# Four probability tiles in place of two in windowed attention, and another order of the kernel's head

## The chip, the core and the metric

The kernel runs on one core of a Trainium2 chip. The metric is device time in microseconds (us) from one launch to its end; a run of the kernel before is given as the median of three.

## What is computed

The input is 16 images of 3 channels, 256 x 256. Each goes through three steps, and `h` (256 rows of 256 numbers per image) is what is returned.

```python
def reference(x, scharr, w_qkv, w_out, sim, gates, q_proj, k_proj, v_proj, o_proj):
    h = tok(x, scharr)                                   # edges
    h = h + attn(layernorm(h), w_qkv, w_out)             # windowed attention
    h = h + ffn(layernorm(h), sim, gates, q_proj, k_proj, v_proj, o_proj)
    return h

# tok: gray = weighted sum of the channels; two 3x3 Scharr filters; sum of the absolute values / 2
# attn: rms_norm, qkv = xn @ w_qkv.T, 16 heads of 64, rotary embedding of q and k,
#       scores masked to q_pos - k_pos in 0..64, softmax, @ v, @ w_out.T
# ffn: 16 experts of width 128: router with thresholds, softmax over the active experts,
#      q, k, v as weighted sums over the experts, attention over the 256 rows of an image, output by experts
```

## The kernel before

Each engine has its own program, written out by hand, and engines meet by semaphores alone; nothing is scheduled by a tool, and each queue runs in the order in which its code is written. The work has two stages over the 16 images: attention with the edges (to about 835 us) and then the experts. Only the first is touched here.

**Names.** Matrix products are made in three passes of high and low parts (`w_hi`, `w_lo`, `x_hi`, `x_lo`), so ScalarE copies the high part of each weight chunk and VectorE subtracts it to get the low part. A *group* is four heads, so an image has four groups `g`; a *pair* `p` is two tiles of a group's softmax, so an image has eight, `2g` (the even one) and `2g + 1` (the odd one). `prob` holds the exponentials of a pair, `masked` the masked scores.

**The loop.** The body for image `n` (`body(n, edges, load)` on every engine; images 1 to 12 in a hardware loop, 0, 13 and 14 written out, 15 in `last_body`) overlaps three images: attention of image `n`, projections of image `n + 1`, edges of image `n + 2`, and the loading of image `n + 3`. In one group TensorE does, in this order: `attend` of the group before (L1207, needs `prob_t` copied), `scores` of the next group (L1178), `project_qk` of image `n + 1` (L1148), `transpose_p` of the even pair (L1200), `project_v` (L1161), `transpose_p` of the odd pair, `project_out` (L1226). In the first group `convolve(n + 2)` (L1115) stands between the two transposes, in the fourth `transpose_x(n + 2)` (L1130).

ScalarE's part of a group: `split_o` and `values`, `exponent` of the even next pair (L796 to L803), `transposed` (L805, copies the transposed probabilities out of PSUM into `prob_t`), `exponent` of the odd next pair, `transposed` again; then `edge_size` (the absolute values `abs_e`, first group), `gray_red` (second group), and `split_x` (fourth group, ahead of the second `transposed`). The exponentials of pair `p` write `prob[p % 2]`, so they wait until pair `p - 2` has been transposed:

```python
act.wait_ge(max_done, PAIRS * n + p + 1)
positive(act, t_done, PAIRS * n + p - 1)
for b in range(BLOCKS):
    last = nc.scalar.activation(prob[:, p % 2, b, :], masked[:, p % 2, b, :], ACT.Exp,
```

VectorE masks the scores (`mask_scores`, L954), takes the row maximum (`row_max`, L961), multiplies for the rotary embedding (`rotate`, L945 and L947), and takes reciprocals of the row sums (`inverse_total`, L967). In single groups it also makes layer statistics, `layer_norm` (L930, writes `xn`), the other two parts of the gray image (L894, L900) and `x_lo` (L937). GpSimd adds the two products of a rotation (L704) and multiplies `prob` by the reciprocals (`normalise`, L709); an add waits until the copies of two groups earlier have left its buffer `rotated`. SP issues those copies (eight DMAs a group, L622, from `rotated` into `qk`), two copies of values, and in the third group the store of the gray image (L598) and the load of its shifted strips `stack` (L608), which the convolution of that image reads one image later.

**The head.** Before the loop, image 0 is prepared up to its first scores and images 1 and 2 up to their edges. The 12 weight chunks are loaded through five raw slots that lie in the space of `qk`; SP issues the first copy into `qk` only when all 12 are split. GpSimd's queue issues the gray stores and stack loads of images 0 to 2.

## Time and profile before

| | |
|---|---|
| median of three runs | 1626.22 us (1624.48 to 1635.06) |
| the profiled execution | 1631.65 us |
| span of its instructions | 1630.0 us |
| mean granted TensorE clock | 0.976 of full speed |
| busy in the span: TensorE matmul, weight load | 88%, 81% |
| busy in the span: VectorE, ScalarE, GpSimd | 70%, 29%, 25% |

The profile was taken from one execution that is 5.4 us above the median. Times in rows count from the start of the span. Matmuls are pipelined and their ends are modelled: the next one may start before the end that a row shows. "Idle" in brackets is the time in which the engine did nothing ahead of the row, with what released it.

### The profile page before, as it was taken

What the parts mean: (1) busy time and instruction counts of PE and PEld (TensorE: products, weight loads), DVE (VectorE), ACT (ScalarE), POOL (GpSimd) and SP (SyncE); (2) the same over time, 40 slices, a digit from 0 to 9 for tenths busy, and PEclk for the clock granted to TensorE, in tenths of its full rate; (3) what the DMA queues carried; (4) which work ended last, traced back from release to release, by engine and by line L of the source; (5) the groups of instructions that cost most, each with busy time, mean ns of one, the idle gap of its engine ahead of it and who ended that gap; (6) DMA issues with size and microseconds to landing.
All of it is one profiled execution on the core that took longest, in us unless ns stands there. A gap on an engine that the chain in (4) does not pass through costs nothing.

```text
span 1630.0 us, 34172 instructions
## 1 busy us (share of the span) xinstructions
PE 1431.7 (88%) x11780; PEld 1315.8 (81%) x11780; DVE 1137.0 (70%) x2700; ACT 467.5 (29%) x1554; POOL 404.6 (25%) x376
## 2 busy tenths in 40 slices
PE   3678888888888878888799999999999999999996
PEld 2567777777777777777689999999999999999994
DVE  4555656666656666565688788887788887788874
ACT  2245545454444544544631100001100000110000
POOL 2434434444444444444320000000000000000000
PEclk9789999999999999999979999999999999999997
DMA  6434444423434442342430000000000000000000
GB/s 210 93 83 107 101 107 98 105 67 89 105 96 111 96 104 63 89 94 56 122 104 27 7 7 0 6 6 6 6 6 4 3 6 6 6 6 6 0 7 13
DMA packets 87959, 90.99 MB, mean 56 GB/s; under 512 B 13248, under 2 KB 82339, under 8 KB 87915
## 3 DMA queue, kind: packets, MB, share of 16 engines
q1 hardware_dynamic: 72779, 70.17, 17.6%
q10 hardware_dynamic: 12544, 12.58, 2.9%
q0 software_dynamic: 2592, 7.65, 1.7%
q8 instruction: 27, 0.44, 0.1%
q14 instruction: 17, 0.14, 0.0%
HBM read 39.99 MB, written 8.43 MB: 30 GB/s over the span
## 4 chain that ended last, share of the span: by engine, by line
PE 75%; ACT 14%; issue 4%; DMA 3%; DVE 2%; POOL 1%; SPq 1%; ACTq 1%; DVEq 0%; POOLq 0%
PE bank L1535 33%; PE bank L1144 12%; PE bank L1580 11%; ACT prob L800 9%; PE bank L1220 4%; PE bank L1204 4%; PE bank L1195 4%; ACT prob_t L808 3%; PE bank L1126 2%; DMA stack<-padded 2%; PE bank L1568 1%; ACT abs_e L781 1%; PE bank L1553 1%; PE bank L464 1%; DMA padded<-gray 1%
## 5 line engine op out<-in xcount | busy, mean ns | idle before, releaser
L1535 PE MATMUL bank<-me,mx_hi 128*128 128x384 f32 x2048 | 532.6, 341 | 0.0
L1535 PEld LDWEIGHTS bank<-me,mx_hi 128*128 128x128 f32 x2048 | 370.4, 188 | 20.8 <-DVE mx_lo L445 0.3
L1418 DVE SCALAR_TENSOR_TENSOR part<-bank,share,part 128x384 f32<-128x384 f32 x448 | 276.1, 617 | 111.1 <-PE bank L1535 97.7
L1535 PE MATMUL bank<-me,mx_lo 128*128 128x384 f32 x1024 | 345.0, 337 | 0.0
L800 ACT ACTIVATE prob<-masked,neg_max 128x128 f32<-128x128 f32 x512 | 199.3, 391 | 285.0 <-PE bank L1204 282.8
L704 POOL TENSOR_TENSOR rotated<-own_part,other_part 128x512 f32<-128x512 f32 x128 | 164.1, 1283 | 378.8 <-DVE other_part L947 361.2
L1461 DVE SCALAR_TENSOR_TENSOR out_part<-bank,share_n,out_part 128x256 f32<-128x256 f32 x448 | 193.8, 478 | 16.3 <-PE bank L1580 11.9
L1535 PEld LDWEIGHTS bank<-me,mx_lo 128*128 128x128 f32 x1024 | 192.5, 188 | 0.0
L1338 POOL TENSOR_TENSOR work<-out_part 128x512 f32<-128x512 f32 x16 | 20.5, 1284 | 593.5 <-DVE out_part L1461 593.5
L1144 PE MATMUL bank<-x_hi,w_hi 128*128 128x256 f32 x512 | 153.7, 300 | 7.3 <-DVE other_part L947 5.8
L1220 PE MATMUL bank<-prob_t,v 128*64 128x128 f32 (+1 forms) x1024 | 76.6, 263 | 91.9 <-ACT prob_t L808 32.8
L709 POOL TENSOR_TENSOR prob<-prob,inv_total 128x512 f32<-128x512 f32 x128 | 135.7, 1060 | 55.8 <-DVE inv_total L967 55.5
L1144 PE MATMUL bank<-x_lo,w_hi 128*128 128x256 f32 x512 | 146.3, 286 | 0.0
L1144 PE MATMUL bank<-x_hi,w_lo 128*128 128x256 f32 x512 | 146.2, 285 | 0.0
L967 DVE RECIPROCAL inv_total<-total 128x4 f32<-128x4 f32 x128 | 22.8, 178 | 172.5 <-ACT prob L800 172.5
L1220 PEld LDWEIGHTS bank<-prob_t,v 128*64 128x64 f32 x1024 | 53.1, 144 | 104.1 <-issue 66.1
L971 DVE TENSOR_TENSOR o_lo<-bank,o_hi 128x512 fp32r<-128x512 f32 x64 | 44.3, 692 | 107.2 <-ACT o_hi L813 107.2
L1144 PEld LDWEIGHTS bank<-x_hi,w_hi 128*128 128x128 f32 x512 | 98.9, 193 | 21.0 <-issue 18.3
L1204 PE MATMUL bank<-ident,prob 128*128 128x128 f32 x512 | 80.8, 281 | 38.8 <-ACT prob_t L808 37.9
L1580 PE MATMUL bank<-mo_hi,mo_t_hi 128*128 128x512 f32 x256 | 104.9, 410 | 2.0 <-DVE out_part L1461 1.1
L1204 PEld LDWEIGHTS bank<-ident,prob 128*128 128x128 f32 x512 | 57.7, 142 | 60.4 <-issue 48.2
L1349 ACT ACTIVATE active<-gated 128x32 f32<-128x32 f32 x16 | 3.7, 230 | 350.8 <-DVE gated L540 350.8
(148 smaller groups left out, 2869.7 us busy)
## 6 DMA issues: line engine op xcount, KB each, us to landing
qk<-rotated SPq DMA_DIRECT2D x512, 64.0 KB, 2.1
x_in<-in_x ACTq DMA_DIRECT2D x16, 768.0 KB, 6.9
stack<-padded SPq DMA_DIRECT2D x39, 288.0 KB
v_cross<-v SPq DMA_DIRECT2D x128, 64.0 KB, 2.0
out<-work POOLq DMA_DIRECT2D x16, 256.0 KB, 2.6
work<-in_w_moe SPq DMA_DIRECT2D x9, 384.0 KB, 4.1
padded<-gray SPq DMA_DIRECT2D x13, 258.0 KB, 2.7
qk<-in_w_qkv SPq DMA_DIRECT2D x8, 384.0 KB, 6.6
```

Of the source, the lines that this page charges most:

```text
L704: nc.gpsimd.tensor_tensor(rotated[:, g % 2, which, :, :], own_part[:, which, :, :], other_part[:, which, :, :], ALU.add).then_inc(rope_add, 1)
L709: nc.gpsimd.tensor_tensor(prob[:, p % 2, :, :], prob[:, p % 2, :, :], inv_total[:, p % 2, :].unsqueeze(2).to_broadcast([P, BLOCKS, KEYS]), ...
L800: last = nc.scalar.activation(prob[:, p % 2, b, :], masked[:, p % 2, b, :], ACT.Exp, bias=neg_max[:, p % 2, b:b + 1], accum_out=total[:, p ...
L808: nc.scalar.activation(prob_t[:, p % 2, :, :], prob_bank[:, :].rearrange("p (b c) -> p b c", b=BLOCKS), ACT.Copy).then_inc(pt_evac, 1)
L1144: last = nc.tensor.matmul(dst, stationary[s](k), moving[m](k), start=(i == 0), stop=(i == len(passes) - 1), **flags)
L1195: last = nc.tensor.matmul(scores_banks(n, g)[head][WINDOW * part:WINDOW * (part + 1), to:to + KEYS], qk[rows, at, 0, WINDOW * b:WINDOW * ( ...
L1204: last = nc.tensor.transpose(prob_bank[:, b * P:(b + 1) * P], prob[:, p % 2, b, :], ident[:, :])
L1220: last = nc.tensor.matmul(o_bank[HEAD_DIM * head:HEAD_DIM * (head + 1), to:to + WINDOW * count], vals, prob_t[:, head, TT * pair + first / ...
L1418: nc.vector.scalar_tensor_tensor(out=(qkv if e == EXPERTS - 1 else part)[:, t, :], in0=src, scalar=by, in1=part[:, t, :], op0=ALU.mult, op ...
L1461: ins = nc.vector.scalar_tensor_tensor(out=out_part[:, i, t:t + 1, :], in0=src, scalar=share_n[:, t, e:e + 1], in1=before, op0=ALU.mult, o ...
L1535: last = nc.tensor.matmul(dst, s[:, ct, t * P:(t + 1) * P], w[:, e, ct, :], start=(n == 0), stop=(n == 3 * CT - 1))
L1580: last = nc.tensor.matmul(down_bank[j % 2][:, :], s[:, t * P:(t + 1) * P], w[:, e:e + 2, :], start=(i == 0), stop=(i == 2))
```

## The change

`prob` has four tiles, used by `p % 4`, and the exponentials of pair `p` wait for the transposes of pair `p - 4` in place of `p - 2`. On TensorE the odd `transpose_p` comes ahead of `convolve` and of `transpose_x`. On ScalarE `split_x` comes behind the last copy. On VectorE both rotations come ahead of both reciprocals, and `gray_green` moves from the second group to the third. On GpSimd both adds come ahead of both normalisations. In the head, the raw slots lie in `masked`, `prob`, `prob_t` and the upper half of `qk`; all five are loaded at once; ScalarE issues the first gray store and stack load; the copies of groups 0 and 1 no longer wait for the weights; the chunks are split in another order between the other work, the convolution of image 1 comes one group later, and the third gray store goes out before the last rotations.

```diff
-        prob = a("prob", [P, 2, BLOCKS, KEYS])
+        prob = a("prob", [P, 4, BLOCKS, KEYS])
...
-        raw_slot = [qk_space[:, i * GROUP_COLS:(i + 1) * GROUP_COLS] for i in range(RAW_SLOTS)]
+        raw_slot = [space.rearrange("p a b c -> p (a b c)")[:, 0:GROUP_COLS]
+                    for space in (masked[:, :, :, :], prob[:, :, :, :], prob_t[:, :, :, :],
+                                  qk[:, 4:6, :, :], qk[:, 6:8, :, :])]
...
-            load_chunk(2)
+            for n in range(2, RAW_SLOTS):
+                load_chunk(n)
             sp.wait_ge(*loaded_stack(0))
-            load_chunk(3)
             sp.dma_start(rope_t[:, 1, :, :], rope).then_inc(rope_loaded, 16)
...
-            sp.wait_ge(w_hi_ready, CHUNKS)
-            sp.wait_ge(w_lo_ready, CHUNKS)
             for g in range(GROUPS):
+                if g == 2:
+                    sp.wait_ge(w_hi_ready, CHUNKS)
+                    sp.wait_ge(w_lo_ready, CHUNKS)
                 move_rotated(0, g)
...
-            store_gray(pool, 0, first_stored)
-            pool.wait_ge(borders_stored, 32)
-            load_stack(pool, 0, first_loaded)
...
                 if g == 1:
+                    store_gray(pool, 2, first_stored)
                     add_edges(1)
                     inverse_root(1)
-                if g == 2:
-                    store_gray(pool, 2, first_stored)
                     load_stack(pool, 2, first_loaded)
...
                     for which in range(2):
                         rotate(n + 1, g, which)
+                    for which in range(2):
                         normalise(n, 2 * g + 2 + which)
...
             def exponent(n, p):
                 act.wait_ge(max_done, PAIRS * n + p + 1)
-                positive(act, t_done, PAIRS * n + p - 1)
+                positive(act, t_done, PAIRS * n + p - 3)
...
-                    last = nc.scalar.activation(prob[:, p % 2, b, :], masked[:, p % 2, b, :], ACT.Exp,
+                    last = nc.scalar.activation(prob[:, p % 4, b, :], masked[:, p % 2, b, :], ACT.Exp,
...
+            weights_high(0)
+            weights_high(1)
+            act.wait_ge(borders_zero, 1)
+            store_gray(act, 0, zero_stored)
+            weights_high(2)
+            act.wait_ge(borders_stored, 32)
+            load_stack(act, 0, zero_loaded)
...
                     exponent(n, 2 * g + 3)
-                    if edges and g == GROUPS - 1:
-                        split_x(n + 2)
                     transposed(n, 2 * g + 1)
                     if edges and g == 0:
                         edge_size(n + 2, (0, 1))
+                    if edges and g == GROUPS - 1:
+                        split_x(n + 2)
...
                     rotate(n + 1, g, 0)
+                    rotate(n + 1, g, 1)
                     inverse_total(n, 2 * g + 2)
-                    rotate(n + 1, g, 1)
-                    inverse_total(n, 2 * g + 3)
                     if edges and g == 1:
...
-                    if load and g == 1:
+                    if load and g == 2:
                         gray_green(n + 3)
+                    inverse_total(n, 2 * g + 3)
                     if load and g == 2:
                         gray_blue(n + 3)
...
-                if g == 1:
+                if g == 2:
                     convolve(1)
...
                     transpose_p(n, 2 * g)
                     for t in range(TT):
                         project_v(n + 1, g, t)
+                    transpose_p(n, 2 * g + 1)
                     if edges and g == 0:
                         convolve(n + 2)
                     if edges and g == GROUPS - 1:
                         transpose_x(n + 2)
-                    transpose_p(n, 2 * g + 1)
                     if g:
                         project_out(n, g - 1)
```

TensorE in the loop's body, first group, from the last matmuls of `project_v` on; `prob` with `ident` are the transposes of the odd pair, `stack` is the convolution, `wo` is `project_out`. Before:

```order
L1144 MATMUL bank<-w_hi,x_hi 128x256
L1144 MATMUL bank<-w_lo,x_hi 128x256
L1144 MATMUL bank<-w_hi,x_lo 128x256
L1126 MATMUL bank<-stack,band 32x512 x8
L1204 MATMUL bank<-ident,prob 128x128 x4
L1236 MATMUL bank<-wo_hi,o_hi 128x256
L1236 MATMUL bank<-wo_lo,o_hi 128x256
```

The same place in the changed kernel, where line numbers are 16 higher:

```order
L1160 MATMUL bank<-w_hi,x_hi 128x256
L1160 MATMUL bank<-w_lo,x_hi 128x256
L1160 MATMUL bank<-w_hi,x_lo 128x256
L1220 MATMUL bank<-ident,prob 128x128 x4
L1142 MATMUL bank<-stack,band 32x512 x8
L1252 MATMUL bank<-wo_hi,o_hi 128x256
L1252 MATMUL bank<-wo_lo,o_hi 128x256
```

The transposes have moved ahead of the convolution; nothing else has moved there.

GpSimd in the loop's body, first group; `rotated` is an add of a rotation, `prob` a normalisation. Before:

```order
L704 TENSOR_TENSOR rotated<-own_part,other_part 128x512
L708 ISA
L709 TENSOR_TENSOR prob<-prob,inv_total 128x512
L698 REGISTER_ALU
L704 TENSOR_TENSOR rotated<-own_part,other_part 128x512
L708 REGISTER_ALU
L709 TENSOR_TENSOR prob<-prob,inv_total 128x512
```

After:

```order
L707 TENSOR_TENSOR rotated<-own_part,other_part 128x512
L701 REGISTER_ALU
L707 TENSOR_TENSOR rotated<-own_part,other_part 128x512
L711 ISA
L712 TENSOR_TENSOR prob<-prob,inv_total 128x512
L711 REGISTER_ALU
L712 TENSOR_TENSOR prob<-prob,inv_total 128x512
```

The second add has moved ahead of the first normalisation.

ScalarE at the start of the head, from the first gray part on; `w_hi` are the weight chunks' high parts and what they are read from is the raw slot. Before:

```order
L773 ACTIVATE gray<-x_in 128x2x256
L822 ACTIVATE w_hi<-qk 128x768 x3
L767 DMA x_in<-in_x 128x6x256
L781 ACTIVATE abs_e<-bank 128x512
L773 ACTIVATE gray<-x_in 128x2x256
```

After:

```order
L773 ACTIVATE gray<-x_in 128x2x256
L822 ACTIVATE w_hi<-masked 128x768
L822 ACTIVATE w_hi<-prob 128x768
L601 DMA padded<-gray 128x2x258
L822 ACTIVATE w_hi<-prob_t 128x768
L611 DMA stack<-padded 36x8x256 x3
L822 ACTIVATE w_hi<-qk 128x768 x2
L767 DMA x_in<-in_x 128x6x256
L781 ACTIVATE abs_e<-bank 128x512
```

The store of the first gray image and the load of its stack now stand on this queue, between the first weight chunks, and two more chunks ahead of the load of the next image.

## Rows read from the trace of the kernel before

**Rows 1.** Waits, whole run: engine, line, releaser: total us, times, longest

```profile
ACT prob L800 <- PE bank L1204: 282.8, 120, 5.7
...
POOL rotated L704 <- DMA qk<-rotated: 15.3, 2, 8.4
```

**Rows 2.** Chain of waits, 287.5 to 336.5 us: start us, us, what

```profile
288.09 3.04 PE bank L1144 x24
...
291.66 0.24 ACT prob L800
...
293.31 0.49 ACT prob_t L808
...
299.09 3.04 PE bank L1144 x24
```

**Rows 3.** Timeline of TensorE around four waits: start us, us, [idle before <- releaser]

```profile
293.94 0.63 PE L1204 MATMUL bank<-ident,prob 128*128 128x128 f32 x4 [0.95 <-ACT prob_t L808]
...
296.94 0.44 PE L1220 MATMUL bank<-prob_t,v 128*64 128x128 f32 x4 [0.96 <-ACT prob_t L808]
...
320.22 0.44 PE L1220 MATMUL bank<-prob_t,v 128*64 128x128 f32 x4 [2.20 <-DVE x_lo L937]
...
333.18 0.69 PE L1220 MATMUL bank<-prob_t,v 128*64 128x128 f32 x4 [2.04 <-ACT abs_e L781]
```

**Rows 4.** Chain of waits, whole run, longest pieces

```profile
65.55 2.01 DMA qk<-rotated
...
86.29 2.69 PE bank L1126 x16
...
97.15 3.28 PE bank L1144 x24
...
131.72 3.05 PE bank L1144 x24
...
327.27 1.85 PE bank L1126 x16
...
704.31 3.05 PE bank L1144 x24
...
784.04 3.04 PE bank L1144 x24
```

**Rows 5.** Timeline of VectorE, second to fourth group of an image

```profile
289.04 0.69 DVE L961 TENSOR_REDUCE neg_max<-masked 128x4 f32<-128x512 f32 x1
...
307.44 1.45 DVE L930 TENSOR_SCALAR xn<-h_all,moments,rstd 128x256 f32 x2
...
318.85 0.69 DVE L937 TENSOR_TENSOR x_lo<-bank,x_hi 128x512 fp32r<-128x512 f32 x1 [0.30 <-ACT x_hi L787]
```

**Rows 6.** GpSimd's two lines in the loop: duration ns min/median/max

```profile
L704 POOL TENSOR_TENSOR rotated<-own_part,other_part x128: 1259/1282/1666, 40.1 to 790.8; 128x512 f32<-128x512 f32 x128
L709 POOL TENSOR_TENSOR prob<-prob,inv_total x128: 1033/1040/1664, 78.3 to 822.9; 128x512 f32<-128x512 f32 x128
```

**Rows 7.** VectorE's L1047 and L930 (ns min/median/max), and GpSimd beside the longest

```profile
L1047 DVE TENSOR_TENSOR w_lo<-qk,w_hi x8: 948/952/3558, 9.4 to 39.9; 128x768 fp32r<-128x768 f32 x8
L1047 DVE TENSOR_TENSOR wo_lo<-qk,wo_hi x4: 681/682/692, 53.5 to 60.1; 128x512 fp32r<-128x512 f32 x4
...
L930 DVE TENSOR_SCALAR xn<-h_all,moments,rstd x32: 400/406/1132, 29.3 to 736.7; 128x256 f32 x24, 128x256 f32<-128x256 f32 x8
...
40.12 2.54 POOL L704 TENSOR_TENSOR rotated<-own_part,other_part 128x512 f32<-128x512 f32 x2
```

**Rows 8.** SP's stack load, and a window: us, busy by engine, clock, DMA share, GB/s

```profile
312.31 1.22 SPq L608 DMA_DIRECT2D stack<-padded  x3
...
325.00:326.00 1.00, 1.00 (x11) 1.00 (x10) 1.00 (x3) 0.11 (x1) 0.00 (x0) 1.00 0.59 136
```

**Rows 9.** The head: convolutions from 75 to 100 us (busy, mean ns | idle before), GpSimd's stack issues

```profile
L1126 PE MATMUL bank<-stack,band 108*32 108x512 f32 x16 | 2.7, 797 | 2.6 <-DMA stack<-padded 2.6
...
L608 POOL DMA_DIRECT2D stack<-padded x9: 666/682/732, 13.4 to 75.2; - x9
```

More of the change, by code:

```diff
@@ L581, in stored_gray @@
             if isinstance(f, int) and f < FIRST:
-                return first_stored, 16 * (f + 1)
+                return (first_stored, 16 * f) if f else (zero_stored, 16)
             return gray_stored, 16 * (f - FIRST + 1)
@@ L586, in loaded_stack @@
             if isinstance(f, int) and f < FIRST:
-                return first_loaded, 16 * TAPS * (f + 1)
+                return (first_loaded, 16 * TAPS * f) if f else (zero_loaded, 16 * TAPS)
             return stack_loaded, 16 * TAPS * (f - FIRST + 1)
@@ L817, in _, with weights_high @@
             gray_red(0)
-            for n in range(CHUNKS):
+            def weights_high(n):
                 act.wait_ge(raw_loaded[n % RAW_SLOTS], 16 * (n // RAW_SLOTS + 1))
@@ L822, in _ @@
                 nc.scalar.activation(hi, slot, ACT.Copy).then_inc(w_hi_ready, 1)
-                if n == 2:
-                    act.wait_ge(*loaded_stack(0))
-                    load_image(1)
-                    edge_size(0, (0,))
-                    gray_red(1)
-                    split_x(0)
-                    load_image(2)
-                if n == 3:
-                    act.wait_ge(rope_loaded, 16)
-                    nc.scalar.activation(rope_t[:, 0, :, :], rope_t[:, 1, :, :], ACT.Copy,
-                                         scale=float(HEAD_DIM) ** -0.5).then_inc(rope_scaled, 1)
-                if n == 7:
-                    values(0, 0)
-                    edge_size(1, (0, 1))
-                    gray_red(2)
+            weights_high(0)
[5 more added lines that the diff above has]
+            load_stack(act, 0, zero_loaded)
+            weights_high(3)
+            weights_high(4)
+            act.wait_ge(*loaded_stack(0))
+            load_image(1)
+            edge_size(0, (0,))
+            gray_red(1)
+            split_x(0)
+            load_image(2)
+            act.wait_ge(rope_loaded, 16)
+            nc.scalar.activation(rope_t[:, 0, :, :], rope_t[:, 1, :, :], ACT.Copy,
+                                 scale=float(HEAD_DIM) ** -0.5).then_inc(rope_scaled, 1)
+            for n in range(RAW_SLOTS, CT * GROUPS):
+                weights_high(n)
+            values(0, 0)
+            gray_red(2)
+            weights_high(8)
+            weights_high(9)
             values(0, 1)
+            weights_high(10)
+            weights_high(11)
             values(0, 2)
+            edge_size(1, (0, 1))
+            values(0, 3)
             split_x(1)
-            values(0, 3)
             exponent(0, 0)
@@ L1043, in _, with weights_low @@
             gray_blue(0)
-            for n in range(CHUNKS):
+            def weights_low(n):
                 dve.wait_ge(w_hi_ready, n + 1)
@@ L1047, in _ @@
                 nc.vector.tensor_tensor(lo, slot, hi.bitcast(F32), ALU.subtract).then_inc(w_lo_ready, 1)
-                if n == 2:
-                    second_edges(0)
-                    layer_stats(0)
-                    layer_moments(0)
-                    layer_norm(0)
-                    gray_green(1)
-                    gray_blue(1)
-                    split_x(0)
-                if n == 4:
-                    dve.wait_ge(rope_scaled, 1)
-                    rotate(0, 0, 0)
-                if n == 5:
-                    rotate(0, 0, 1)
-                if n == 7:
-                    rotate(0, 1, 0)
-                if n == 8:
-                    rotate(0, 1, 1)
-                if n == 9:
-                    layer_stats(1)
-                    layer_moments(1)
-            for g in range(2, GROUPS):
-                rotate(0, g, 0)
-                if g == 2:
-                    layer_norm(1)
-                    gray_green(2)
-                rotate(0, g, 1)
-                if g == 2:
-                    gray_blue(2)
+            for n in range(RAW_SLOTS):
+                weights_low(n)
+            second_edges(0)
+            layer_stats(0)
+            layer_moments(0)
+            layer_norm(0)
+            gray_green(1)
+            gray_blue(1)
+            split_x(0)
+            weights_low(5)
+            dve.wait_ge(rope_scaled, 1)
+            rotate(0, 0, 0)
+            rotate(0, 0, 1)
+            weights_low(6)
+            weights_low(7)
+            rotate(0, 1, 0)
+            rotate(0, 1, 1)
+            weights_low(8)
+            gray_green(2)
+            weights_low(9)
+            rotate(0, 2, 0)
+            gray_blue(2)
+            rotate(0, 2, 1)
+            weights_low(10)
+            weights_low(11)
+            layer_stats(1)
+            layer_moments(1)
+            rotate(0, 3, 0)
+            layer_norm(1)
+            rotate(0, 3, 1)
             dve.wait_ge(mask_loaded, 16)
@@ L1203, in transpose_p @@
                 for b in range(BLOCKS):
[L1204 removed]
+                    last = nc.tensor.transpose(prob_bank[:, b * P:(b + 1) * P], prob[:, p % 4, b, :], ident[:, :])
                 last.then_inc(t_done, 1)
```

9 lines of the change are left out of this document (4 added, 5 removed).

## The prediction

> **What bounds the kernel now.** I read three views in turn: the list of waits, the chain of waits through one image, and the timelines of the engines around the waits that this chain crosses. The attention stage runs to about 835 us; the expert stage behind it is not edited, so only the first half is in question. The list of waits gives the first hint: ScalarE, in line 800 (the exponentials), waited 282.8 us in 120 waits for TensorE's line 1204, the transposes of the probabilities [rows 1]. ScalarE's idle time would be free if nobody waited for ScalarE. The chain shows that TensorE does [rows 2]. In one group of four heads (288.09 to 299.09, 11.00 us) it goes: projections, transposes of the even tile, four exponentials (from 291.66, as soon as the transposes are over), the copy of the transposes (293.31), transposes of the odd tile, again exponentials and a copy, attention, scores. The exponentials of the next tile write the buffer that the transposes have just freed, and the copy that TensorE waits for stands behind them on ScalarE.
>
> TensorE pays 0.95 us at the odd transposes and 0.96 at the attention [rows 3]. So a group holds 11.00 - 1.91 = 9.1 us of work by the modelled ends. By starts it is less: 24 matmuls in 3.04 us [rows 2] are one per 0.13 us, while a matmul's modelled end lies 0.28 behind its start, so each wait hides about 0.15 more and the work is 8.8. I take 8.9. Two groups of an image cost more. In the fourth, attention of the next image waits 2.20 us for x_lo; in the first, 2.04 us for abs_e, the convolution's absolute values [rows 3], and there the matmuls behind the wait run long.
>
> The image period is the distance of the starts at 131.72 and 704.31, twelve images: 572.59/12 = 47.72 us [rows 4].
>
> **The change in the loop.** Times are from the start T of a group's projections.
>
> *Exponentials.* With four tiles, the even exponentials wait only for the row maxima. In this group the first maximum runs 289.04 to 289.73, T+1.65 [rows 5]; four exponentials take 1.6 (291.66 to 293.25, [rows 2]), so they end at T+3.3. Even transposes end at T+3.5 (291.6), the copy at 4.15 (0.6 long as an estimate from its 0.49 in the chain). TensorE reaches the odd transposes at 4.8: no wait, 0.6 spare. Odd exponentials 4.1 to 5.7, copy to 6.3, seen by TensorE at 6.4 (as before: copy's 0.49 over at 293.80, transposes at 293.94, [rows 2, 3]); it gets to the attention at 6.7: no wait, 0.3 spare. So 1.9 to 2.2 us per group go, and TensorE's own work is late next. VectorE's ten to thirteen instructions of up to 0.7 us [rows 5] and GpSimd's 4.6 (two adds, two normalisations, [rows 6]) fit into 8.9.
>
> *Normalise behind both rotations on GpSimd, and both reciprocals behind both rotations on VectorE.* VectorE ends the second rotation at about T+6.0 (T+5.4 without the residual), GpSimd's add of it ends at 7.25; two normalisations of 1.04 and adds of 1.28 [rows 6] put the second normalisation's end at T+9.4. They are needed at T+8.9+3.0 and +4.8: over 2 us spare, priced at nothing. Uncovered, it would delay the next transposes one for one.
>
> *First group: convolution behind the odd transposes.* The convolution ends at T+7.05 (1.85 us long, [rows 4]), abs_e takes 1.0 beside project_out, attention can start about T+8.4; TensorE arrives at 8.55. The 2.04 goes; the group is 8.9+1.85 = 10.75.
>
> *Fourth group: transpose_x behind the odd transposes, split_x behind the copy.* x_hi ends at T+6.85, x_lo (0.69) at 7.55, and TensorE resumes 0.67 later, as it does before (x_lo ends 319.54, TensorE resumes 320.22, [rows 3, 5]); it arrives at 7.1, so 1.1 of the wait stays.
>
> *Third group: layer_norm, gray_green, the odd reciprocal and gray_blue, beside GpSimd.* Here I add a cost. One w_lo subtraction took 3.56 us where its median is 0.95, and it ran until GpSimd's two adds of 40.12 to 42.66 were over; xn's pair took 1.45 us (two at 0.41 by the median) beside a normalisation [rows 5, 7]. So VectorE instructions of this kind (two inputs from SBUF, or xn) lose to a busy GpSimd. After the change xn comes at T+5.5, when GpSimd has an add and a normalisation back to back until 7.7; then come xn 0.75, gray_green 0.65, the reciprocal, gray_blue 0.6: ends T+9.9 where 8.5 was needed. VectorE enters the fourth group 1.4 late; the odd copy and x_lo are late by about 1.05, so x_lo ends at 8.6, TensorE resumes at 9.27, and with attention and scores (2.1) the group is 11.35. Bounds: nothing (10.3), or 2.5 (one w_lo excess, 3.56-0.95).
>
> The Trainium skill (page "SBUF — State Buffer", section "Who interferes with whom") says that a VectorE instruction with two SBUF inputs contends with a GpSimd instruction that reads SBUF, and that whichever issues second blocks fully. By that rule the order chosen here costs time in the third group; the rows on w_lo and xn agree. Without it the image would be 1.05 us shorter.
>
> *SP and the DMAs.* gray_done comes at T+9.9 of the third group, somewhat earlier than before (xn's pair alone ended at T+9.8, [rows 5]); the next convolution stands about 25 us after that T where it was 28 (299.09 to 327.27). Before, the load was issued at 312.31 and the DMAs' busy share fell to 0.59 in the microsecond from 325 on [rows 8]: at most 13.7 us for everything together. Load issue (T+12.7) plus 13.7 is T+26.4, the convolution at 8.9+11.35+4.8+0.4 = T+25.5. Since that burst also holds the later copies and an image load, the stack itself lands earlier; I price this at 0, with 0.9 as the upper bound.
>
> Image: 8.9+8.9+11.35+10.75 = 39.9 us, 7.8 less than 47.72; twelve images 93.8. Image 0 from its second group, 97.15 to 131.72 [rows 4]: 34.57 becomes 29.15, 5.4. Images 13 and 14 up to the last group's start (704.31 to 784.04, 79.7): 13 has no gray work in the third group and no loop end, 38.35; 14 has three plain groups, 26.7; 65.05 in all, 14.7. The last group feeds DMAs that set the tail: 1. Sum 115.
>
> **The head.** Now the copies of the rotated heads wait for the last wo_lo, which starts at 60.1 and lasts 0.69 [rows 7]; the last of the copies lands at 67.56 [rows 4], and the third rotation waited for it. With the raw slots outside of the first two groups' qk, this 6.8 us leaves the path. The third stack landed only just before 86.29, when TensorE had ended its projections 2.6 earlier: it waited that long for the DMA [rows 9]. From that convolution's start to the next group's at 97.15 it took 10.9 us, with matmuls at the lower clock (the convolution 2.69, in the loop 1.85, [rows 4]) and with exponentials, copy and abs_e one behind the other after it. With the odd transposes ahead this is 1.85 + 1.0 + 0.3 for abs_e + 2.1 = 5.3, so 5.6 go. About 2 go because the first gray store and stack load leave GpSimd's queue, whose stack issues took 0.68 us each [rows 9] for three, and ScalarE's I take as SP's, well under it. Against it: two more weight chunks are loaded beside the first gray store. Sum 6.8+2.6+5.6+2 = 17. Bounds: -3 (the first load lengthens by the 2.6 that the third one was late, nothing else gained) and 25 (as much again as the 7.5 from 60.1 to 67.56, if the copies and stack loads of all later images move up with it).
>
> Total 115+17 = 132. The profiled execution took 1631.65 us (span 1630.0), so 1499.6; it was 5.4 above the median 1626.22 of the three runs. From the median: 1494.
>
> **The rivals.**
> 1. *The wait moves instead of going* (0.15). The spare times of 0.3 and 0.6 us are small; if ScalarE comes 0.7 late in each group, four groups give 2.8 an image, over 14 images 39 us: 1533. For it: only one maximum in advance of each exponential. Against it: ScalarE's work in a group (two times four exponentials, four copies) is 5.2 of 8.9 us.
> 2. *The head gives nothing* (0.10): 1626-115 = 1511, or 1514 with the lower bound. For it: its DMAs were already saturated.
> 3. *No lock between VectorE and GpSimd* (part of the forecast): 13 images by 1.05, 1480.
> 4. *The change doesn't do what it says* (0.03): the exponentials stand in the same place of ScalarE's order, only their wait is weaker. If the maxima were late, nothing would come of the loop and 1609 (the head alone) would remain, at the edge of what can be told from no change. Against it: a maximum at T+1.65 when transposes end at T+3.55.
> 5. *Slower* (0.02): both normalisations now stand behind both adds on GpSimd, and the add of a group waits until copies of two groups earlier have left its buffer. The longest such wait was 8.4 us [rows 1], in the head. The saturated stretch now meets a shorter image: if the adds of the first and second groups both pay it, an image pays 16.8, 9.0 more than the 7.8 gained: 12 x 9.0 less 17 and 21 (the rest) is 70 over: 1696. It decides beyond 9 us an image. Against it: the list has only two such waits in the whole run, and by the schedule above the copies land some 3 us before they are needed (an estimate).
>
> **How the numbers follow.** Forecast with its small variants 0.70, the rivals 0.15, 0.10, 0.03, 0.02. The range takes the head's upper bound together with no lock at the low end (1494-13-8 = 1473, and some for 8.8 instead of 8.9) and rival 1 at the high end: 1468 to 1535. A measurement of this kernel can tell about 1% from no change; faster by more than that has 0.95 (forecast, rivals 1 and 2), within 1% 0.03, slower 0.02.
>
> **What would show it.** In the changed profile: starts of the loop's first projections 39 to 41 us apart; ScalarE's exponentials no longer released by TensorE's transposes; no idle at the odd transposes; one wait for x_lo of 1 to 2.5 us per image and hardly one for abs_e; xn beside GpSimd long in the third group; the second group of image 0 starting at about 79 instead of 97.15. Wrong would be: a period above 43, a wait for normalise or for the stack at TensorE in each image, or GpSimd waiting for copies.

## The result, and the profile after

The changed kernel takes 1486.36 us (median of four runs, 1483.76 to 1490.50), the kernel before beside it 1628.03: a ratio of 0.913, 95% interval 0.909 to 0.917, 142 us less. The forecast was 1494. The profiled execution took 1487.45 us, its span is 1485.5 (before 1631.65 and 1630.0).

Lines of the changed kernel stand lower down, by 16 on TensorE, 13 on VectorE and 3 on GpSimd and SP, and in the same place on ScalarE: the transposes are L1220 (were L1204), attention L1236 (L1220), the convolution L1142 (L1126), the projections L1160 (L1144), `neg_max` L974, `xn` L943, `x_lo` L950, GpSimd's adds and normalisations L707 and L712.

The list of waits of the whole run, changed kernel (engine, line, releaser: total us, times, longest), answers to [rows 1]:

```profile
ACT prob L800 <- DVE neg_max L974: 106.9, 62, 2.3
...
POOL rotated L707 <- DMA qk<-rotated: 78.7, 11, 8.8
```

The exponentials are released by the row maxima now, not by TensorE's transposes. And GpSimd waits 79 us for the copies of the rotated heads, where it waited 15.

The chain of waits through one image and over the whole run, changed kernel (start us, us, what), answers to [rows 2, 4]:

```profile
57.48 1.28 POOL rotated L707
...
74.16 1.90 PE bank L1142 x16
76.08 1.09 ACT abs_e L781 x2
77.22 1.12 PE bank L1236 x24
...
79.37 3.04 PE bank L1160 x24
...
107.54 3.05 PE bank L1160 x24
...
303.11 3.05 PE bank L1160 x24
...
314.03 3.05 PE bank L1160 x24
...
576.41 3.05 PE bank L1160 x24
```

How to read them: the first groups of images 1 and 13 start at 107.54 and 576.41, so an image takes 468.87/12 = 39.07 us (before 47.72, forecast 39.9). The first group of the image shown takes 10.92 (303.11 to 314.03).

TensorE's waits in these twelve images, 107.54 to 576.41, and the one of the image shown (timeline: start us, us, [idle before <- releaser]), answer to [rows 3]:

```profile
PE bank L1236 <- DVE x_lo L950: 13.1, 12, 1.2
...
340.06 0.44 PE L1236 MATMUL bank<-prob_t,v 128*64 128x128 f32 x4 [1.13 <-DVE x_lo L950]
```

Over the twelve images of before (131.72 to 704.31) the same list had four lines:

```profile
PE bank L1204 <- ACT prob_t L808: 29.0, 36, 1.0
PE bank L1220 <- DVE x_lo L937: 25.6, 12, 2.3
PE bank L1220 <- ACT abs_e L781: 24.5, 12, 2.1
PE bank L1220 <- ACT prob_t L808: 22.7, 24, 1.0
```

All waits for `prob_t` and `abs_e` are gone, and half of that for `x_lo`: 101.8 - 13.1 = 88.7 us. The loop gained more, 103.7. The other 15 us stand in the busy time, shown by the windows of the same twelve images, first the changed kernel, then before (start:end, us, busy by engine, granted clock, DMA share, GB/s):

```profile
107.54:576.41 468.87, 455.76 (x5618) 417.67 (x5617) 354.64 (x673) 280.70 (x1009) 247.22 (x216) 1.00 0.51 117
```

```profile
131.72:704.31 572.59, 470.69 (x5617) 424.28 (x5617) 353.18 (x673) 280.14 (x1009) 250.37 (x216) 0.99 0.40 95
```

TensorE runs the same 5618 matmuls (one record short before) and is "busy" 14.9 us less, partly by the granted clock (0.99 before, 1.00 now). Windows of single images of before show how much. The first of these two ran at full clock, the second is one of four whose clock fell to its lower level, half of full, about where TensorE's wait for `abs_e` ends, as in the row at 333.18 of [rows 3]:

```profile
179.11:226.37 47.26, 38.71 (x470) 34.89 (x469) 29.41 (x57) 23.35 (x85) 20.86 (x18) 1.00 0.42 98
226.37:275.13 48.76, 40.27 (x469) 36.24 (x469) 29.50 (x57) 23.35 (x85) 20.86 (x18) 0.97 0.40 95
```

In the eight images at full clock TensorE is busy for 38.7 us each, in the four others for 40.2 to 40.3, and those images are some 1.5 us longer; together that is 6.3 of the 14.9. No image of the changed kernel has such a stretch. The other 8.6 fit what modelled ends do: with a wait behind it, a matmul's tail counts as busy, without one the next matmul starts inside it. Over the 72 waits that are gone that makes 0.12 us each; the prediction took 0.15. No experiment separates this part.

Where the 144.5 us of span went, from the starts in the chain: up to the second group of image 0 17.8 (97.15 - 79.37), the rest of image 0 6.4 (34.57 - 28.17), twelve images 103.7, images 13 and 14 15.0 (the last group starts at 641.0 where it did at 784.0), 1.6 behind it.

### The profile page after: what moved, and what is told of

Its sections match the earlier page's. It is cut to its first block, busy times and chain, and to the rows that moved or that the text cites. A ratio compares the mean times of both kernels' runs of the same rounds, so it can differ in the third digit from the quotient of the medians.

```text
span 1485.5 us, 34195 instructions
## 1 busy us (share of the span) xinstructions
PE 1405.8 (95%) x11780; PEld 1302.6 (88%) x11780; DVE 1141.0 (77%) x2700; ACT 468.9 (32%) x1554; POOL 398.4 (27%) x372
## 4 chain that ended last, share of the span: by engine, by line
PE 75%; DVE 10%; issue 5%; ACT 5%; DMA 2%; POOL 2%; SPq 1%; DVEq 0%; ACTq 0%; POOLq 0%
PE bank L1551 35%; PE bank L1596 12%; PE bank L1160 10%; PE bank L1236 4%; PE bank L1252 3%; PE bank L1211 2%; ACT prob L800 2%; PE bank L1142 2%; DVE masked L967 2%; PE bank L1220 2%; DVE xn L943 2%; DVE gray L907 1%; PE bank L1584 1%; PE bank L1569 1%; DVE own_part L958 1%
## 5 line engine op out<-in xcount | busy, mean ns | idle before, releaser
L707 POOL TENSOR_TENSOR rotated<-own_part,other_part 128x512 f32<-128x512 f32 x128 | 163.6, 1300 | 268.3 <-DVE other_part L960 189.6
L1160 PE MATMUL bank<-x_hi,w_hi 128*128 128x256 f32 x512 | 151.9, 297 | 3.3 <-DVE other_part L960 1.8
L712 POOL TENSOR_TENSOR prob<-prob,inv_total 128x512 f32<-128x512 f32 x128 | 138.8, 1101 | 35.0 <-DVE inv_total L980 35.0
L1160 PE MATMUL bank<-x_lo,w_hi 128*128 128x256 f32 x512 | 145.2, 284 | 0.0
L1160 PE MATMUL bank<-x_hi,w_lo 128*128 128x256 f32 x512 | 144.9, 283 | 0.0
L1160 PEld LDWEIGHTS bank<-x_hi,w_hi 128*128 128x128 f32 x512 | 97.4, 190 | 15.1 <-issue 15.1
L1596 PE MATMUL bank<-mo_hi,mo_t_lo 128*128 128x512 f32 x256 | 101.6, 397 | 0.0
L1596 PE MATMUL bank<-mo_lo,mo_t_hi 128*128 128x512 f32 x256 | 100.1, 391 | 0.0
L1160 PEld LDWEIGHTS bank<-x_lo,w_hi 128*128 128x128 f32 x512 | 97.5, 190 | 0.0
L1160 PEld LDWEIGHTS bank<-x_hi,w_lo 128*128 128x128 f32 x512 | 97.4, 190 | 0.0
L800 ACT ACTIVATION_READ_ACCUMULATOR prob<-masked,neg_max 128x1 f32 x512 | 96.5, 188 | 0.0
```

The source lines that it names most:

```text
L707: nc.gpsimd.tensor_tensor(rotated[:, g % 2, which, :, :], own_part[:, which, :, :], other_part[:, which, :, :], ALU.add).then_inc(rope_add, 1)
L712: nc.gpsimd.tensor_tensor(prob[:, p % 4, :, :], prob[:, p % 4, :, :], inv_total[:, p % 2, :].unsqueeze(2).to_broadcast([P, BLOCKS, KEYS]), ...
L800: last = nc.scalar.activation(prob[:, p % 4, b, :], masked[:, p % 2, b, :], ACT.Exp, bias=neg_max[:, p % 2, b:b + 1], accum_out=total[:, p ...
L1160: last = nc.tensor.matmul(dst, stationary[s](k), moving[m](k), start=(i == 0), stop=(i == len(passes) - 1), **flags)
L1596: last = nc.tensor.matmul(down_bank[j % 2][:, :], s[:, t * P:(t + 1) * P], w[:, e:e + 2, :], start=(i == 0), stop=(i == 2))
```

## The experiments

Times are medians; ratios are to runs of the kernel before on the same chip, with 95% intervals. A "period" is the mean of the twelve images between the first groups of images 1 and 13. The changed kernel itself, run again beside runs 4 to 6, took 1487.10 us (ratio 0.913, 0.911 to 0.915; expected 1480 to 1492), period 39.06. In its profile the second group of image 0 starts at 80.30, in the first one at 79.37: two runs of one kernel differ by 0.9 us there.

**1. Four tiles alone, everything else as before.**

```diff
-        prob = a("prob", [P, 2, BLOCKS, KEYS])
+        prob = a("prob", [P, 4, BLOCKS, KEYS])
...
-                positive(act, t_done, PAIRS * n + p - 1)
+                positive(act, t_done, PAIRS * n + p - 3)
```

(and `p % 4` for `p % 2` wherever `prob` is indexed)

> The kernel before with four probability tiles and the weaker wait of the exponentials alone; every order and the head stay as before. Theory (the tiles carry the loop's gain, the orders little): plain groups 8.85 us in place of 11.0, the first group about 11.1, the fourth about 9.9, an image 38.5 to 39.2 us, the run 1495 to 1510 us. Rival (the tiles help only with the new orders of TensorE, VectorE and GpSimd): an image above 43 us, the run above 1550 us.

Measured: 1511.14 us (0.927, 0.925 to 0.930), period 39.64. 117 us less by the tiles alone; just above the theory's range, far from the rival. TensorE's waits in its twelve images:

```profile
PE bank L1220 <- DVE x_lo L937: 12.6, 11, 1.2
PE bank L1220 <- ACT abs_e L781: 6.3, 12, 0.5
```

So the tiles by themselves remove both waits for `prob_t` in every group, and shorten the other two. What the new orders add in the loop is 0.57 us an image (39.64 to 39.07); the 0.5 for `abs_e`, gone in the changed kernel, is about as much. It is a balance: experiment 4 shows that one of the new orders costs 0.36, so that the others are worth some 0.9.

**2. The head alone.** The changed head with the loop of before.

```diff
-        prob = a("prob", [P, 4, BLOCKS, KEYS])
+        prob = a("prob", [P, 2, BLOCKS, KEYS])
...
-                    transpose_p(n, 2 * g + 1)
                     if edges and g == 0:
                         convolve(n + 2)
...
+                    transpose_p(n, 2 * g + 1)
```

(against the changed kernel; the loop's bodies of all engines as before)

> The changed head in front of the loop of before (two tiles, all old orders). Theory (head and loop are independent): the second group of image 0 starts near 81 us in place of 97.15, the image period stays at 47.2 to 47.8 us, the run is 1606 to 1614 us. Rival (the head gains only because the loop behind it is faster): the run stays within 5 us of before.

Measured: 1616.99 us (0.993, 0.990 to 0.995); the second group of image 0 starts at 83.32, period 47.71. That is 11 us less than before, short of the theory's 1606 to 1614 and of its 81 us; the rival, within 5 us of before, fell. The head alone moves that start by 13.8. The other 4.0 of the changed kernel's 17.8 come only with the loop's part, which image 0 runs too.

**3. The orders alone.** The changed kernel with two tiles and the old wait.

```diff
-                positive(act, t_done, PAIRS * n + p - 3)
+                positive(act, t_done, PAIRS * n + p - 1)
```

(and two tiles, `p % 2`)

> The changed kernel with two probability tiles: the new head and all new orders, but the exponentials wait for the transposes two pairs back as before. Theory (the tiles carry the loop's gain): the waits of 0.95 us at the odd transposes and at the attention come back in plain groups (11.0 us), only the first group gains about 1 us from the moved convolution, an image is 46 to 47 us, the run 1585 to 1605 us. Rival (the orders carry the gain): an image near 39 us, the run near 1490 us.

Measured: 1617.19 us (0.993, 0.990 to 0.996), period 47.70: no more than the head alone. I had expected 1585 to 1605. TensorE's waits in the twelve images show a part of why:

```profile
PE bank L1220 <- ACT prob_t L808: 45.0, 48, 1.0
PE bank L1236 <- DVE x_lo L950: 26.5, 12, 2.3
PE bank L1236 <- ACT prob_t L808: 22.7, 24, 1.0
```

The wait for `abs_e` (24.5) is gone, but the one at the odd transposes now comes 48 times in place of 36 (45.0 us in place of 29.0): in the first group the convolution had stood ahead of those transposes and covered it. The same convolution covers one wait or the other, not both. Only with four tiles is there no second one. The four waits of before add up to 101.8 us, these three to 94.2. The 7.6 of difference don't show in the period, and the windows of its images say why; two that follow each other:

```profile
310.56:357.38 46.82, 38.89 (x470) 34.91 (x469) 29.50 (x56) 23.28 (x84) 20.67 (x18) 1.00 0.37 86
357.38:405.71 48.33, 40.39 (x469) 36.20 (x469) 30.05 (x57) 23.45 (x85) 20.68 (x18) 0.97 0.43 105
```

Seven of the twelve images have a stretch at the lower clock here, four did before. At full clock an image takes 46.8 us (inside the 46 to 47 that I had expected), where it took 47.2 to 47.4: the orders are worth 0.4 us an image with two tiles, and the clock took it back. Of the kernels profiled, those with two tiles (before, 2 and 3) have such images, 4, 4 and 7 of the twelve, and those with four tiles have none; why there are more in this one no run shows.

**4. gray_green back in the second group** (VectorE, all else as changed).

```diff
-                    if load and g == 2:
+                    if load and g == 1:
                         gray_green(n + 3)
```

> The changed kernel with the gray image's second part back in the second group on VectorE. Theory (in the third group it waits for GpSimd, and VectorE enters the fourth group late by what the trace shows, 0.5 to 0.7 us, which comes out at x_lo): an image 38.3 to 38.7 us in place of 39.1, the run 5 to 9 us below the changed kernel's. Rival (the lateness is covered): within 1.5 us of it.

Measured: 1481.41 us (0.909, 0.907 to 0.911), period 38.70, 0.36 an image less than the changed kernel beside it. TensorE's wait for `x_lo` fell from 13.1 to 8.6 us over twelve images. The place that the change gave to this instruction costs time, as expected.

**5. TensorE's wait placed later.** The waits for `x_lo`, `abs_e`, the copies and the score banks are for what the scores and the projections read, and for PSUM banks that they write; attention itself doesn't need them. Here they stand ahead of the last four of attention's 24 matmuls.

```diff
-                    if g == 0:
-                        pe.wait_ge(x_lo_done, n + 2)
...
-                    scores_ready(n, g + 1)
-                    if g:
-                        attend(n, g - 1)
+                    def banks_free():
+                        if g == 0:
+                            pe.wait_ge(x_lo_done, n + 2)
+                        if edges and g == 1:
+                            pe.wait_ge(abs_done, 2 * (n + 2) + 2)
+                        scores_ready(n, g + 1)
...
+                        attend(n, g - 1, banks_free)
```

> The changed kernel with TensorE's waits for x_lo, abs_e and the scores' banks behind the first 20 of the attention's 24 matmuls, which read none of these. Theory (TensorE's 1.13 us for x_lo in each image is a wait that the attention could cover): about 0.9 us less per image, the run 10 to 14 us below the changed kernel's. Rival (what follows x_lo is the end of the loop's round, not the wait): less than 4 us.

Measured: 1469.56 us (0.903, 0.901 to 0.905), period 37.87. That is 17.5 below the changed kernel, more than expected, and the fastest version here together with 6 and 10. The list of TensorE's waits over the twelve images is empty, and the window shows it busy from end to end:

```profile
105.81:560.24 454.43, 454.43 (x5618) 417.26 (x5617) 354.51 (x673) 280.68 (x1009) 247.16 (x217) 1.00 0.53 121
```

**6. Both 4 and 5.**

> Both edits of the two runs before. Theory: they add up until TensorE has no wait left in the loop: an image 37.5 to 37.9 us, the run 14 to 20 us below the changed kernel's (1466 to 1474 us). Rival (one covers the other): no lower than the better of the two.

Measured: 1469.64 us (0.902, 0.900 to 0.904), period 37.87. That lies in the theory's range too, because 5 alone had left TensorE no wait; but nothing adds up, and the rival is right: gray_green's move is worth 0.36 us an image only as long as TensorE waits for `x_lo`, and nothing when that wait is behind the attention.

**7. In the head, the first copies wait for all weight chunks again.**

```diff
-                if g == 2:
+                if g == 0:
                     sp.wait_ge(w_hi_ready, CHUNKS)
```

> The changed kernel in which, in the head, the copies of the rotated heads of image 0 wait again for all twelve weight chunks, all else as changed. My sum priced the removal of this wait at 6.8 us. If that is right, the second group of image 0 starts about 6.8 later than 79.4 us (86), the period of the loop stays at 39.1 and the time is about 1493 beside 1486 to 1487 for the changed kernel. Rival: the wait was only one of several in the same stretch (weights, projections, rotations), and the copies are wanted later than they land; then the start moves by under 2 us and the time stays within 2 of the changed kernel.

Measured: 1495.98 us (0.918, 0.914 to 0.921), 9 above the changed kernel; the second group of image 0 starts at 89.93, 10.6 later (9.6 by the other profile of the changed kernel); period 39.06. Its chain shows the whole detour:

```profile
51.79 1.21 DVE wo_lo L1060 x2
...
57.73 9.21 DMA qk<-rotated
...
67.07 1.27 POOL rotated L707
```

The same add in the timeline of GpSimd before, with its idle time ahead:

```profile
67.69 2.50 POOL L704 TENSOR_TENSOR rotated<-own_part,other_part 128x512 f32<-128x512 f32 x2 [6.90 <-DMA qk<-rotated]
```

The last `wo_lo` releases the copies, the last of these lands at 66.9, and only then the third rotation's add runs: at 67.07, in the changed kernel at 57.48, before at 67.69. In this head the wait is worth some 10 us, not 6.8. But that is not the wait alone. The last `wo_lo` ends at 53.00 here, where it ended at 60.8 before; yet the copies land at the same time, because the last of them takes 9.21 us from its issue where it took 2.01 [rows 4]. It is issued while the third image's stack is loaded (issues from 56.17 on), and the DMAs are busy throughout (share 0.88 to 1.10 from 57 to 67 us, 0.40 before from 62 to 68). At 2 us the add would have run at about 59.9, an estimate from these rows, 2.4 later than in the changed kernel. That copies and stack load collide is read from these rows; no run separates them.

**8. The first gray store and stack load on GpSimd again.**

```diff
+            store_gray(pool, 0, zero_stored)
+            pool.wait_ge(borders_stored, 32)
+            load_stack(pool, 0, zero_loaded)
             add_edges(0)
...
-            store_gray(act, 0, zero_stored)
...
-            load_stack(act, 0, zero_loaded)
```

> The changed kernel in which GpSimd issues the first gray store and the first stack load again, in place of ScalarE. I priced this move at 2 us: the second group of image 0 at about 81.4 in place of 79.4, time about 1488 to 1489. Rival: GpSimd has nothing else to do there and the move is worth nothing; time within 1 us of the changed kernel.

Measured: 1488.28 us (0.914, 0.912 to 0.917); the second group of image 0 at 79.80, between the 79.37 and the 80.30 of the changed kernel's two profiles. The move can't be told from nothing there, where I had priced 2. The time, 1.2 to 1.9 above the changed kernel's two medians, is too near to them to decide.

**9. Four buffers for the rotated heads.** The add of a group then waits for copies that are one image old.

```diff
-        rotated = a("rotated", [P, 2, 2, 2, ROWS])
+        rotated = a("rotated", [P, GROUPS, 2, 2, ROWS])
...
-                    if g >= 2:
-                        pool.wait_ge(moved[g - 2], 16 * MOVES * (m + 1))
-                    else:
-                        positive(pool, moved[g + 2], 16 * MOVES * m)
+                    positive(pool, moved[g], 16 * MOVES * m)
```

> The changed kernel with four buffers for the rotated heads in place of two, so that an add on GpSimd waits for the copies of the same group one image earlier and not for those of two groups earlier. Theory: GpSimd's waits of 6 to 8 us for the copies, once an image, cost nothing, because what comes behind the add is not wanted for some microseconds; they go from the list of waits, the period stays within 0.1 us of 39.07 and the time within 1.5 us of the changed kernel. Rival (the mechanism that I named as the slower case): they hold back the normalisations and with them TensorE; then the period falls by 0.3 us or more and the time by 4 or more.

Measured: 1488.38 us (0.914, 0.912 to 0.917), period 39.04: no difference. GpSimd's waits over the twelve images, first the changed kernel, then this one:

```profile
POOL rotated L707 <- DVE other_part L960: 135.0, 37, 6.4
POOL rotated L707 <- DMA qk<-rotated: 78.7, 11, 8.8
```

```profile
POOL rotated L704 <- DVE other_part L957: 213.0, 48, 5.7
```

135.0 + 78.7 = 213.7, and 213.0: the wait for the copies is gone and the same idle time stands under another name. GpSimd simply has that much to spare, and the copies came last by a little.

**10. Four buffers and the late wait.**

> Four buffers for the rotated heads together with TensorE's wait for x_lo, abs_e and the score banks placed ahead of the last 4 of the 24 attention matmuls. Theory: with the late wait TensorE has no semaphore wait left in the loop, so that the buffers give nothing: 1468 to 1471 beside 1469.6 with the late wait alone, period 37.8 to 37.9. Rival: with the shorter image the wait for the copies is about to bind, and the buffers give 2 us or more.

Measured: 1469.44 us (0.903, 0.900 to 0.905), period 37.87: as with the late wait alone. The copies don't bind at the shorter image either.

## Why the prediction was right, and where its sizes were off

**What bound the kernel** was right: TensorE behind `prob_t`, because exponentials and copies stood one behind the other on ScalarE. Experiment 1 shows it directly: the weaker wait, with the tiles that it needs, gives 117 of the 142 us. What the prediction left unnamed is the clock: it saw that the matmuls behind the wait for `abs_e` run long, but not why, and took 7.8 us off the mean image of before, 47.72; 0.5 of that mean is the four images with a stretch at the lower clock.

**The loop: 39.07 where 39.9 was forecast.** Windows over the four groups of one image, changed kernel (columns as above):

```profile
303.11:314.03 10.92, 10.92 (x129) 8.94 (x129) 5.92 (x12) 6.44 (x23) 5.13 (x5) 1.00 0.76 177
314.03:322.87 8.84, 8.84 (x114) 8.47 (x113) 7.69 (x19) 5.87 (x22) 4.63 (x5) 1.00 0.25 62
322.87:331.70 8.83, 8.83 (x114) 8.46 (x113) 8.76 (x15) 5.35 (x21) 4.99 (x6) 1.00 0.29 71
331.70:342.22 10.52, 9.39 (x120) 8.95 (x117) 7.20 (x14) 5.74 (x22) 5.86 (x5) 1.00 0.67 147
```

First, second and third group were forecast at 10.75, 8.9 and 8.9: right within 0.2, TensorE busy throughout. The fourth was forecast at 11.35 and takes 10.5. The step that was mis-sized is the 1.05 us for VectorE losing to GpSimd in the third group. I had let `xn` wait until GpSimd's add and normalisation were both over. The timeline of VectorE and of GpSimd in that group, changed kernel, answers to [rows 5]:

```profile
328.24 1.71 DVE L943 TENSOR_SCALAR xn<-h_all,moments,rstd 128x256 f32 x2
329.87 1.52 DVE L907 SCALAR_TENSOR_TENSOR gray<-x_in,gray 128x512 f32<-128x512 f32 x1
...
331.43 0.69 DVE L913 SCALAR_TENSOR_TENSOR gray<-x_in,gray 128x512 f32<-128x512 f32 x1
...
328.57 1.38 DVE L943 TENSOR_SCALAR xn<-h_all,moments,rstd 128x256 f32 x1
...
328.45 1.35 POOL L707 TENSOR_TENSOR rotated<-own_part,other_part 128x512 f32<-128x512 f32 x1
...
329.76 1.09 POOL L712 TENSOR_TENSOR prob<-prob,inv_total 128x512 f32<-128x512 f32 x1
331.56 1.46 POOL L712 TENSOR_TENSOR prob<-prob,inv_total 128x512 f32<-128x512 f32 x1 [0.71 <-DVE inv_total L980]
```

The second `xn` starts at 328.57, 0.12 behind GpSimd's second add, takes 1.38 in place of 0.41 and ends 0.15 behind that add's end at 329.80. It does not wait for the normalisation that follows at once. gray_green starts 0.11 behind that normalisation, takes 1.52 in place of about 0.69 and ends 0.54 behind its end at 330.85. Then the second reciprocal runs late, GpSimd waits 0.71 for it, so gray_blue starts first and takes its 0.69, and the normalisation that starts 0.13 later takes 1.46 in place of 1.04. So in this group each of these waits lasts for one instruction of the other engine, whichever came second does the waiting, and the two take turns; `xn` takes 1.37 to 1.38 in all twelve images. gray_blue ends at 332.12, T+9.25 and not T+9.9: VectorE enters the fourth group 0.75 late instead of 1.4. x_lo runs from 338.74 to 339.44 (340.06 less the 0.62 that stands in the chain between x_lo and attention), T+7.74 by the fourth group's start. What it would be without lateness is shown by experiment 4, where VectorE enters the fourth group in time (T+8.5 of the third). The fourth group's start and x_lo in its chain:

```profile
330.32 3.05 PE bank L1160 x24
...
336.98 0.70 DVE x_lo L950
```

There x_lo ends at T+7.36, where 7.55 was forecast. So half of the 0.75 reaches x_lo, 0.38, and 0.37 is taken up, as forecast (0.35). Wrong were the lateness, 0.75 for 1.4, and by 0.2 the time from which it counts.

The Trainium skill (page "SBUF — State Buffer", section "Who interferes with whom") says that the engine that issues first holds the shared ports "for the whole instruction". The rows of this group agree, in both directions: I had added two GpSimd instructions up where `xn` lost to one. That this order costs time holds as well: experiment 4 puts one of the instructions back and gains 0.36 us an image. But the row on which I had built the sum, `w_lo` in the head [rows 7], doesn't agree, though the prediction said so: it started at 39.9, ahead of the adds at 40.12 that it waited for. It is the same in the changed kernel (VectorE, then GpSimd):

```profile
38.62 4.01 DVE L1060 TENSOR_TENSOR w_lo<-prob_t,w_hi 128x768 fp32r<-128x768 f32 x1
39.26 2.54 POOL L707 TENSOR_TENSOR rotated<-own_part,other_part 128x512 f32<-128x512 f32 x2
```

There it starts 0.64 ahead of the first of two adds, takes 4.01 in place of 0.95 and ends 0.83 behind the second: by its recorded start it did not come second, and it got no turn between them. So the lateness could not be told from these rows beforehand, and what decides between one instruction and two is open.

**The head: 17.8 where 17 was forecast (16.9 by the other profile), with its terms mis-sized against each other: the sum is luck.** By rows it is three pieces. The third rotation's add runs 10.2 earlier (57.48 for 67.69). From there to the last convolution of the head it takes 1.9 less (74.16 - 57.48 = 16.7 for 86.29 - 67.69 = 18.6). From that convolution to the second group it takes 5.7 less (5.21 for 10.86 [rows 4]; forecast 5.3). The first piece is the copies' wait, some 10 by experiment 7 in place of 6.8, with the earlier split of the weights and the collision of copies and stack load in it: I had taken the distance from the end of the last `wo_lo` to the last landing, as if without the wait the add would run at 60.8, but it runs as soon as GpSimd has issued its stack load, at 57.48. The second stands where I had 2.6 for the late stack, for which nothing waits any more, and 2 for the gray store off GpSimd's queue, which can't be told from nothing (experiment 8). The third was right in size. In experiment 2 that stretch still takes 8.91 (74.41 to 83.32), so 3.7 of the 5.7 belong to the loop's order and tiles, which image 0 runs too. And a part is the clock. The same stretch, before and changed:

```profile
86.29:97.15 10.86, 7.62 (x77) 4.58 (x77) 0.87 (x2) 4.17 (x13) 5.74 (x5) 0.55 0.49 112
74.16:79.37 5.21, 4.00 (x73) 2.26 (x73) 0.54 (x2) 2.86 (x7) 4.22 (x4) 1.00 0.35 88
```

Before, the granted clock was at its lower level over most of it, after TensorE had stood 2.6 us for the stack [rows 9]; in the changed kernel it was full. By the chain, convolution, attention and scores took 2.69, 1.98 and 1.92 us and take 1.90, 1.12 and 1.03, which is 2.5 of the 5.7. The prediction had put in the loop's durations and given no reason why the clock should be higher.

**Priced at nothing, and no wait of TensorE in the loop shows otherwise:** the normalisations behind both adds, the stack load of SP, the order of the reciprocals. **Wrong, but free:** I had estimated that the copies land some 3 us before they are needed. GpSimd waits for them in 11 of 12 images, 7 us on average (78.7/11), which I had named as a sign that the slower rival is at work. Experiments 9 and 10 show that this wait costs nothing: four buffers remove it and the period doesn't change. Rival 5's bound was also added up wrongly: by the prediction's own gain, 132 over twelve images, such a wait makes the kernel slower beyond 11 us an image, not 9.

**The rivals.** Rival 1 (the wait moves) fell: no wait at the odd transposes, and the spare 0.3 us before the attention was enough. Rivals 2 and 4 fell with experiments 2 and 1. Rival 5 had the wait right and its price wrong: nothing waits behind it. Rival 3 (no lock) would have been 1480: the lock is there, and gray_green's share of it is worth 5.7 us (experiment 4), but it costs less than the 1.05 us an image that I gave it, and the measured time lies between the two.

## What to carry to other kernels

Look at a wait on an idle engine for who waits behind it: ScalarE at 29% busy held TensorE because its exponentials waited for the very transposes that stood ahead of its copy, and a second pair of buffers broke that circle at once. A reorder that covers one wait may uncover another until the buffer is there: with two tiles the new orders took away 24.5 us of waiting for `abs_e` and brought 16.0 back at the odd transposes, and the run was no shorter; with four tiles both waits are gone. Compare windows at the same granted clock before saying what an order is worth: 0.4 us an image stood behind two periods that looked equal. And put a wait ahead of the first instruction that needs it, not at the head of a block: moving it behind 20 of 24 matmuls gave another 17.5 us.

## What was not expected of the hardware

Where VectorE and GpSimd hold each other up, they take turns in the third group of the changed kernel: a VectorE instruction of 0.41 us takes 1.38 beside one GpSimd add, but not longer when a second GpSimd instruction follows without a gap; and GpSimd's own normalisation takes 1.46 in place of 1.04 when VectorE came first. This is no rule: `w_lo` in the head waits for two adds in a row. In the kernel of experiment 1, add and normalisation alternate on GpSimd. Its timeline of VectorE and of GpSimd there:

```profile
307.24 0.68 DVE L947 TENSOR_TENSOR other_part<-bank,rope_t 128x512 f32<-128x512 f32 x1
...
307.99 1.28 DVE L930 TENSOR_SCALAR xn<-h_all,moments,rstd 128x256 f32 x1
...
309.19 1.36 DVE L930 TENSOR_SCALAR xn<-h_all,moments,rstd 128x256 f32 x1
...
306.83 1.29 POOL L704 TENSOR_TENSOR rotated<-own_part,other_part 128x512 f32<-128x512 f32 x1 [3.03 <-DVE other_part L947]
308.07 1.04 POOL L709 TENSOR_TENSOR prob<-prob,inv_total 128x512 f32<-128x512 f32 x1
309.07 1.32 POOL L704 TENSOR_TENSOR rotated<-own_part,other_part 128x512 f32<-128x512 f32 x1
```

Each `xn` ends 0.16 behind the end of one GpSimd instruction (309.27 for 309.11, 310.55 for 310.39). The first had started 0.08 ahead of that instruction, beside the last 0.13 of an add, and did not get through between the two; the second started 0.12 behind and lost once. `other_part`, with one of its two inputs in a PSUM bank, takes its usual 0.68 in the middle of an add.
